# GpSimd's clearing of the padded values in an AdaLN transformer block, without its wait for the second half's normalisation

### What does this kernel compute?

```python
mod = (silu(c) @ wmod).reshape(8, 6, 1, -1)        # sa, ca, ga, sb, cb, gb
ga = (2 * (ga >= 0) - 1) * maximum(abs(ga), 0.25)  # the same for gb
h = layernorm(x) * (1 + ca) + sa
ckv = gelu(h @ wkv + bkv);  v = ckv @ wv + bv
q = gelu(rope(h @ wqr + bqr));  k = gelu(rope(h @ wkr + bkr))
x = x + ga * (softmax(causal(q k^T / sqrt(8))) @ v @ wo + bo)
h = layernorm(x) * (1 + cb) + sb
# sigmoid scores, top 8 of 16 experts, combine weights, and the shared expert
x = x + gb * (sum_e combine_e * (silu(h wg_e) * (h wu_e)) wd_e + shared(h))
```

### What does the change do?

The wait for the second half's normalisation ahead of the clearing of vpad is taken out. The clearing, the wait behind it and everything else stay.

```diff
             pool.memset(mcol[:, :, :, :].bitcast(F32), 0.0).then_inc(pool_zero, 1)
             for g in range(2, QUADS):
                 pool.memset(k_stack[:, g, :, HT:S].bitcast(F32), 0.0).then_inc(pool_zero, 1)
-            pool.wait_ge(dve_ln1[1], LN_STEPS)
             pool.memset(vpad[:, :, :, :], 0.0).then_inc(pool_zero, 1)
             pool.wait_ge(pool_zero, 5)
             for r in range(2):
```

### Where does the old version spend its time?

How to read it: one execution, slowest core, us unless ns; L and a number is a source line. 1 busy time by engine, 2 the same in 40 slices (tenths; PEclk the granted TensorE clock), 3 DMA queues, 4 the chain that set the end, 5 groups by cost and what they waited for, 6 DMA issues and landing times. The chain is left out here.

```text
span 118.5 us, 2568 instructions; the slowest of 8 cores (116.4 to 118.5 us)
## 1 busy us (share of the span) xinstructions
PE 107.9 (91%) x873; PEld 86.7 (73%) x873; DVE 78.1 (66%) x205; ACT 76.8 (65%) x181; POOL 69.4 (59%) x120
## 2 busy tenths in 40 slices
PE   5996994995999999899999999999999989999970
PEld 2464671855687667588658796998989979999960
DVE  5645995699892979797684466388893882243422
ACT  3810726848567524586709895777688977978860
POOL 7754058844999999963401425446357257467570
PEclk9999999599999999999999999999999999999999
DMA  2999995000061000000000000000000001000001
GB/s 56 188 275 318 309 338 203 0 8 0 0 141 38 3 6 0 0 0 6 0 0 0 6 0 0 0 6 3 0 0 0 8 0 44 0 0 0 6 0 44
DMA packets 3288, 5.94 MB, mean 50 GB/s; under 512 B 299, under 2 KB 2636, under 8 KB 2892
## 3 DMA queue, kind: packets, MB, share of 16 engines
q1 hardware_dynamic: 2860, 5.39, 15.8%
q10 hardware_dynamic: 416, 0.39, 1.4%
HBM read 5.00 MB, written 0.26 MB: 44 GB/s over the span
## 5 line engine op out<-in xcount | busy, mean ns | idle before, releaser
L378 POOL TENSOR_TENSOR xt<-xt,probs 128x256 f32<-128x256 f32 x33 | 24.2, 734 | 19.2 <-ACT probs L509 16.6
L662 DVE TENSOR_REDUCE mx<-banks 128x2 f32<-128x768 f32 (+3 forms) x24 | 24.4, 1040 | 8.4 <-PE banks L880 8.3
L463 ACT ACTIVATE probs<-banks 128x768 f32<-128x768 f32 (+1 forms) x24 | 20.7, 889 | 8.8 <-PE banks L899 8.7
L732 DVE TENSOR_TENSOR probs<-probs,banks 128x256 f32<-128x256 f32 x34 | 14.0, 420 | 12.7 <-PE banks L977 8.4
L977 PE MATMUL banks<-wd_raw,probs 128*128 128x128 f32 x136 | 20.7, 281 | 1.2 <-DVE probs L732 0.9
L509 ACT ACTIVATE probs<-banks,comb 128x128 f32<-128x128 f32 x62 | 18.8, 365 | 2.9 <-PE banks L977 1.7
L977 PEld LDWEIGHTS banks<-wd_raw,probs 128*128 128x128 f32 x136 | 17.5, 190 | 3.0 <-issue 1.6
L367 POOL TENSOR_SCALAR_AFFINE_SELECT probs<-probs 128x256 f32<-128x256 f32 x32 | 12.1, 407 | 10.2 <-ACT probs L463 9.8
L877 PE MATMUL banks<-k_stack,q_stack 128*128 128x512 f32 (+1 forms) x44 | 15.2, 420 | 1.9 <-ACT hT L416 1.6
L899 PE MATMUL banks<-qm_stack,k_stack 128*128 128x256 f32 (+1 forms) x96 | 15.0, 286 | 0.9 <-DVE k_stack L635 0.8
L899 PEld LDWEIGHTS banks<-qm_stack,k_stack 128*128 128x128 f32 x96 | 12.6, 189 | 1.7 <-DVE k_stack L635 1.0
(11 more groups left out here) (136 smaller groups left out, 217.6 us busy)
## 6 DMA issues: line engine op xcount, KB each, us to landing
wg_raw<-in_wg SPq DMA_DIRECT2D x1, 1088.0 KB, 9.7
wu_raw<-in_wu SPq DMA_DIRECT2D x1, 1088.0 KB, 12.3
wd_raw<-in_wd SPq DMA_DIRECT2D x1, 1088.0 KB, 14.5
k_stack<-rot SPq DMA_DIRECT2D x4, 128.0 KB, 2.6
proj_sb<-in_proj SPq DMA_DIRECT2D x1, 277.0 KB, 5.5
xt<-in_x SPq DMA_DIRECT2D x2, 128.0 KB, 5.7
trig_sb<-in_trig ACTq DMA_DIRECT2D x1, 256.0 KB, 6.7
trig_sb<-in_trig SPq DMA_DIRECT2D x1, 256.0 KB, 8.3
```

What stands on the lines that cost most here:

```text
L378: pool.tensor_tensor(y, y, ye[:, n % BUFFERS, :], ALU.add).then_inc(pool_sum, 1)
L463: act.activation(probs[h][:, g % 2, 2 * p:2 * p + 2, 512 * b:512 * b + width], two_banks("col", h, g, b, p)[:, :, 0:width], ACT.Exp, scale ...
L662: v.tensor_reduce(mx_of, src, AX.X, ALU.max).then_inc(dve_rows, 1)
L732: v.tensor_tensor(hid[:, n % BUFFERS, :], th[:, n % BUFFERS, :], bank("gate_up", n)[:, HT:2 * HT], ALU.mult).then_inc(dve_hid, 1)
```

### How long did it take before?

| | |
|---|---|
| median of 3 runs | 121.01 us (120.99 to 122.46) |
| profiled execution, its own time | 120.58 us |
| its span, slowest core (core 2) | 118.5 us |
| spans of the 8 cores | 116.4 to 118.5 us |
| busy on core 2 | TensorE 107.9, VectorE 78.1, ScalarE 76.8, GpSimd 69.4 us |
| VectorE, L662 row maxima x24 | 24.4 us busy |
| GpSimd, L378 sums of experts x33 | 24.2 us busy |

### What was expected?

Bound: ScalarE's queue, its signs ahead of hT waiting for GpSimd behind the vpad clearing. Slowest span 118.5 to 116.2 saves 2.3 us; 121.0 - 2.3 is 118.7, plus 0.1 for later gaps: 118.8 us, range 118.0 to 120.3.

### What happened to the run time?

The kernel now needs 1.8% more time.

The changed kernel takes 123.87 us (median of 5 runs, 122.59 to 124.42) against 121.00 us before on the same chip (5 runs, 120.82 to 122.46). The ratio is 1.018, with a 95% interval of 1.010 to 1.026: slower beyond the noise, by about as much as the prediction had it faster; whether by over 2% stays open. The profiled execution took 123.87 us itself, with a slowest span of 121.8 us (core 2) against 118.5 us.

The account below looks back on a forecast made before the run.

Parts of the forecast that it names:

- ScalarE's wait for the signs goes, and hT no longer waits for GpSimd: ScalarE, ahead of the second half's hT: its 2.50 us wait for GpSimd's signs ends, hT runs some 2.2 us earlier.
- the term in the sum: VectorE's idle gap on a core like core 4: 1.63 us gained, span 117.8 to 116.2 us.
- VectorE is busy up to its idle gap either way, so what is gained is that gap: VectorE, before its second row maximum: gain is 1.63 us on core 4, 2.17 on core 2; most should reach the end.
- way to end slower: Moved clearing, beside VectorE's statistics and first rotations, holds VectorE up for all its 1.81 us: with 1.63 gained, 121.2 us.
- With the hole filled that loss may go: TensorE on core 2, clock 0.57 in 20 to 24 us: filling the hole may win back up to about 1 us.

### Why was the prediction wrong?

The forecast was 118.8 us (118.0 to 120.3), with 3% for slower by over 2%; the measured 123.87 is outside on the slow side.

The main cause is that GpSimd's early clearing of vpad shuts out one small VectorE instruction, the tensor_scalar that starts the second half's root (128x2, 0.17 us alone), for 1.96 to 3.54 us, and that TensorE, left with a hole of 2.0 us behind it, then runs at half clock on six of eight cores. With the clearing put off until that instruction and the next one are done, the kernel took 120.41 us; with the two rewritten as scalar_tensor_tensor and the clearing left early, 120.31 us; the early clearing added to the kernel before, with nothing gained by it, brought the hold and the hole back on every core, and the half clock on seven. The second cause is a second hole on TensorE, 1.05 us ahead of the first column scores, behind which the clock falls too, with the hold or without. As ratios to the kernel before: 1.018 for the changed kernel, 0.991 without the hold and its hole, 0.978 with the second hole filled as well. So 2.7% goes with the first cause and 1.3% with the second, each ratio being known to about 0.7%; with the hold kept, filling the second hole took it from 1.010 to 0.990.

Step by step:

- **ScalarE's wait for the signs goes, and hT no longer waits for GpSimd: right.** ScalarE's 2.50 us wait is gone, and so is the gap ahead of VectorE's second row maximum. Its worth was right too: on cores whose clock never fell, the kernel without the hold took 115.6 us on average against 117.2 before, which is 1.6; 1.63 us was the term in the sum.
- **"VectorE is busy up to its idle gap either way, so what is gained is that gap": this step failed.** It put the cost of the moved clearing on VectorE at nothing. Cores at full clock took 117.3 us after the change, the same as before (117.2), where the kernel without the hold took 115.6: the hold costs 1.7 us and eats the gain. In the kernel before, with the early clearing only added, it cost 1.2 us. The mechanism was in the prediction, as its way to end slower, but its price of 121.2 us lay outside the stated range, and the 3% was for a slowdown of over 2%, which that price does not reach. The profile of before could have given it more weight: on core 3 the same instruction started beside the k_stack memsets and took 2.01 us instead of 0.17, on core 0 it took 1.05 us, each time until those memsets ended.
- **"With the hole filled that loss may go": wrong in direction.** The clock that the prediction hoped to win back on some cores is lost on most. TensorE's hole at 18 us is filled, but the hold opens one of 2.0 us at 11 us, and the one ahead of the first column scores, at 25 to 28 us, grows from about 0.7 to 1.05 us. Behind them TensorE ran at 0.50 of its clock from 13 to 20 and from 30 to 37 us on the slowest core. Of 40 core readings after the change 32 had a mean clock under 0.975, of 160 before only 9; in the changed kernel such cores took 120.0 us on average, against 117.3 at full clock.
- **The price of the way to end slower, 121.2 us, left the clock out.** It set the clearing's 1.81 us against the gain of 1.63, which is near what the hold costs by itself. With the hold kept and both holes filled with matmuls on zeros the kernel took 120.02 us (ratio 0.990), and with the first alone filled 122.82 us (1.010). From 120.02 to 123.87 it is 3.85 us between the medians, and 3.4 us by the two ratios, 0.990 and 1.018; that is the clock. The slowest of eight cores sets the time, so one core in eight that falls is enough.

Without the hold and with the second hole filled the kernel took 118.64 us, next to the forecast 118.8, but that is another kernel than the one forecast, and the agreement is partly luck: the forecast had no term for the second hole, and with the hold gone alone the time was 120.41.

The Trainium skill tells of this hold: in "SBUF — State Buffer", section "SBUF: two separate sides", GpSimd and VectorE share one pair of ports, which is locked for a whole instruction; a VectorE instruction in a two-port mode, or with two SBUF inputs against a GpSimd instruction that reads, waits for it. The traces agree on the second of these conditions: the same step with two SBUF inputs ran in 0.16 us beside a memset, which reads nothing. On the first they fit as far as they go: the tensor_scalar with one SBUF source waited 2.66 us, but no trace shows in which mode it ran. In one point they differ from a lock for one instruction: the waiting instruction was let in only after two or three memsets in a row, 3.54 us on one core, though the longest memset takes 1.80.

What stays open is why exactly the second hole grows from about 0.7 to 1.05 us. It goes with the lost wait for the signs and not with the hold: in the kernel before with the early clearing added, all eight cores had the hold; the three on which ScalarE still waited for the signs had a second hole of 0.64 to 0.66 us, and the five on which it did not had 1.05. The timelines show TensorE waiting there for the same VectorE instruction (k_stack) in both cases. No run changes that wait alone. Nor did any run fill the hole at 18 us of the kernel before alone.

### What carries over to other kernels?

Before a GpSimd instruction is moved to an idle place, look at what VectorE does there, at the shortest instructions too: here a tensor_scalar of two elements per partition, with a single SBUF source, waited for a whole row of GpSimd's memsets, while other forms beside them did not wait. Cores whose input lands at different times show such a hold in the trace before the change is made: look up the same instruction on all eight. And price a new hole on TensorE by the granted clock behind it, not by its length; where it can't be closed, a few matmuls on zeros in a bank that is free (here thirteen, worth 3.4 us by the ratios) can keep the clock.

### What did the runs show of the hardware?

- A VectorE tensor_scalar of 128x2 in float32, SBUF to SBUF, takes 0.17 us alone and up to 3.54 us beside GpSimd's memsets in the changed kernel (3.76 us in the one with both holes filled). It was not let in between memsets that follow each other without a gap. bn_stats and bn_aggr ahead of it ran beside the memsets in 0.49 us for two and 0.25 us for two, as they do elsewhere in the kernel, and a scalar_tensor_tensor of 128x2 with two SBUF inputs took 0.16 us.
- Behind a hole of 1.05 us on TensorE, with one of 0.47 us shortly after, the clock fell to 1.2 GHz on five of eight cores in the profile of the kernel whose clearing was put off behind the two tensor_scalars: on two of them for about 3.4 us, on three for about 6.8 us (core 3, from 26 to 32.8 us). Once four matmuls stood in the hole of 1.05 us, it did so on none of the 72 core readings of the kernel with the hold and on none of the 32 of the kernel without. Cores of one kernel with the same holes differ: after the change cores 4 and 6 kept full clock behind 2.00 us. The Trainium skill, in "TensorE: Matmul & The Clock Gate", section "Part 1: The HAM clock gate (the "warmup" mystery)", has the clock follow how busy TensorE has been lately; the runs with the filled holes agree.
